# A ring of two for the leading parts of the mixed inputs, the rest's product last, single fillers, and new queues, in an adaLN + RWKV + MoE kernel

## What was changed

`mixed_h` has two buffers in place of three, used in turn by k, v and r of chunk after chunk; `high` waits until the products that read the buffer two groups earlier are done. `lgT` lies in the space of `combT`, so `logits_out` waits for the products that read `combT`. In `up` the product with the rest of the input (`h2_l`) comes last, and only it waits for the rest; `logits` is split in the same way. `fill` issues one product after a wait on a semaphore that is given with it; there are ten in place of six. The PSUM banks of projections and up products are dealt anew, and the queues of TensorE, VectorE and ScalarE are in a new order (GpSimd's queue is written out, in the order that it had).

```diff
-        mixed_h = sb("mixed_h", [P, 3, KH, CH], F32R)
+        mixed_h = sb("mixed_h", [P, 2, KH, CH], F32R)
...
+        combT_at = -(-nc.sbuf_base // 32) * 32
         combT = sb("combT", [P, CH], F32R)
-        lgT = sb("lgT", [2 * E, CH])
+        lgT = nc.alloc_sbuf_tensor_at("lgT", [2 * E, CH], F32, offset=combT_at)
...
             def logits_out(c):
                 ac.wait_ge(lgT_mm, c.n + 1)
+                wait(ac, comb_mm, NP * c.n)
...
             def high(c, w):
-                i = SPLIT.index(w)
+                q = len(SPLIT) * (c.n - SPLIT_FROM) + SPLIT.index(w)
                 ac.wait_ge(mixed_done, 3 * KH * c.n + KH * (w + 1))
-                nc.scalar.activation(mixed_h[:, i, :, :], mixed[:, w, :, :], ACT.Identity).then_inc(high_done, 1)
+                if q >= 2:
+                    before = SPLIT[(q - 2) % len(SPLIT)]
+                    ac.wait_ge(kvr_mm, 3 * KH * (SPLIT_FROM + (q - 2) // len(SPLIT)) + KH * (before + 1))
+                nc.scalar.activation(mixed_h[:, q % 2, :, :], mixed[:, w, :, :], ACT.Identity).then_inc(high_done, 1)
...
             def logits(c):
-                pe.wait_ge(h2lo_done, c.n + 1)
+                pe.wait_ge(norm2.h_done, KH * (c.n + 1))
...
                 for kc in range(KH):
                     nc.tensor.matmul(cb[0:2 * E, :], gw_hl[:, kc, :], h2_h[:, kc, :],
                                      start=(kc == 0), stop=False, skip_group_check=True)
+                pe.wait_ge(h2lo_done, (c.n + 1))
+                for kc in range(KH):
                     last = nc.tensor.matmul(cb[0:E, :], gw_hl[:, kc, 0:E], h2_l[:, kc, :],
                                             start=False, stop=(kc == KH - 1), skip_group_check=True)
...
                 if i == 0:
-                    pe.wait_ge(h2lo_done, c.n + 1)
+                    pe.wait_ge(norm2.h_done, KH * (c.n + 1))
...
-                for w, rhs in ((w_up_h, h2_h), (w_up_h, h2_l), (w_up_l, h2_h)):
+                for w, rhs in ((w_up_h, h2_h), (w_up_l, h2_h), (w_up_h, h2_l)):
                     for kc in range(KH):
+                        if n == 2 * KH and i == 0:
+                            pe.wait_ge(h2lo_done, (c.n + 1))
...
-            def fill(bank, n):
-                if n == 4:
-                    pe.wait_ge(x1_done, 2)
-                for _ in range(n):
-                    nc.tensor.matmul(bank[:, :], ident[:, :], w_nat[:, K, :, :].rearrange("p a h -> p (a h)"),
-                                     start=True, stop=True)
+            def fill(bank, s, value):
+                pe.wait_ge(s, value)
+                nc.tensor.matmul(bank[:, :], ident[:, :], w_nat[:, K, :, :].rearrange("p a h -> p (a h)"),
+                                 start=True, stop=True)
...
             project(c0, (0,))
             project(c0, (1,))
             project(c0, (2,))
+            turn1(c1, 0)
+            turn1(c1, 1)
+            turn_square(O)
             project(c0, (3,))
             modulate_rest()
             project(c0, (4,))
             turn_gates()
             project(c0, (5,))
-            turn_square(O)
-            turn1(c1, 0)
-            turn1(c1, 1)
+            fill(yo[0], gateT_done, 1)
+            fill(yo[0], gateT_done, 1)
+            fill(yo[0], gateT_done, 1)
+            fill(yo[0], gateT_done, 1)
             project(c1, (0,))
             project(c1, (1,))
             attn(c0, 0)
             attn(c0, 1)
             project(c1, (2,))
             project(c1, (3,))
-            fill(yo[1], 4)
-            fill(yo[1], 1)
+            fill(yo[1], x1_done, 2)
+            fill(yo[1], x1_done, 2)
+            fill(yo[1], x1_done, 2)
+            fill(yo[1], x1_done, 2)
+            turn2(c0, 0)
+            turn2(c0, 1)
             project(c1, (4,))
             project(c1, (5,))
-            turn2(c0, 0)
-            turn2(c0, 1)
+            fill(yo[1], x1_done, 2)
             turn1(c2, 0)
+            turn1(c2, 1)
             logits(c0)
-            turn1(c2, 1)
             up(c0, 0)
...
```

More of the change, by code:

```diff
@@ L153, in adaln_rwkv_moe @@
             (3, 0, 1, 2, 3, 0),
[L154 to L159, removed]
+            (2, 3, 3, 1, 0, 3),
+            (0, 2, 1, 0, 0, 3),
+            (3, 3, 0, 3, 1, 1),
+            (0, 1, 3, 2, 0, 1),
+            (1, 3, 2, 0, 0, 3),
+            (2, 3, 0, 2, 1, 0),
         )
         UP_BANK = (
[8 rows of a table removed]
[8 rows of a table added]
         )
@@ L384, in rstd, with rstd1, rstd2 @@
                                         ).then_inc(norm.rstd_done, 1)
[L386 to L391, removed]
+            @of_chunk
+            def rstd1(c):
+                rstd(norm1, c)
+            @of_chunk
+            def rstd2(c):
+                rstd(norm2, c)
+            c0, c1, c2, c3, c4, c5, c6, c7 = (chunk(n) for n in range(NC))
+            rstd1(c0)
+            rstd1(c1)
+            rstd2(c0)
+            rstd1(c2)
+            rstd2(c1)
+            rstd1(c3)
+            rstd2(c2)
+            rstd1(c4)
+            rstd2(c3)
+            rstd1(c5)
+            rstd2(c4)
+            rstd1(c6)
+            rstd2(c5)
+            rstd1(c7)
+            rstd2(c6)
+            rstd2(c7)
         @block.scalar
@@ L667, in _ @@
             normalise2(c0, 3)
+            state_exponentials(c1, 1, 0)
+            state_exponentials(c1, 1, 1)
+            affine2(c0, 0, 0)
+            affine2(c0, 0, 1)
             normalise1(c2, 0)
@@ L714, in _ @@
             state_exponentials(c2, 0, 1)
+            high(c2, 1)
+            state_falls(c2, 1, 0)
+            state_falls(c2, 1, 1)
             state_exponentials(c2, 1, 0)
-            part_mix(c2, 2, 1)
             state_exponentials(c2, 1, 1)
+            comb_out(c0)
+            add_bias(c2, 2)
+            add_bias(c2, 3)
             normalise2(c1, 0)
@@ L825, in _ @@
             state_exponentials(c4, 0, 0)
+            normalise2(c3, 2)
             state_exponentials(c4, 0, 1)
             normalise2(c3, 3)
+            add_bias(c4, 2)
+            add_bias(c4, 3)
+            affine2(c3, 0, 0)
+            affine2(c3, 1, 0)
             state_falls(c4, 1, 0)
@@ L976, in _ @@
             part_mix(c7, 2, 0)
+            part_mix(c7, 2, 1)
             silu(c5, 2)
+            high(c7, 0)
+            high(c7, 1)
+            silu(c5, 3)
             gap_out(c5)
@@ L1543, in _ @@
             up(c5, 0)
+            up(c5, 1)
+            up(c5, 2)
+            logits(c5)
+            turn1(c7, 0)
             project(c6, (4,))
             project(c6, (5,))
-            up(c5, 1)
-            logits(c5)
-            turn1(c7, 0)
-            up(c5, 2)
             turn1(c7, 1)
             up(c5, 3)
+            turn_logits(c5)
             up(c5, 4)
-            turn_logits(c5)
+            up(c5, 5)
             attn(c6, 0)
             attn(c6, 1)
+            up(c5, 6)
             project(c7, (0,))
-            up(c5, 5)
             project(c7, (1,))
-            up(c5, 6)
+            turn_comb(c5)
             up(c5, 7)
-            turn_comb(c5)
+            spread_comb(c5, 1)
             up(c5, 8)
-            spread_comb(c5, 1)
+            spread_comb(c5, 2)
             up(c5, 9)
-            spread_comb(c5, 2)
-            project(c7, (2,))
             spread_comb(c5, 3)
             spread_comb(c5, 4)
+            project(c7, (2,))
             project(c7, (3,))
-            down(c5, 0)
             turn2(c6, 0)
             turn2(c6, 1)
+            down(c5, 0)
             down(c5, 1)
+            logits(c6)
+            up(c6, 0)
             project(c7, (4,))
+            turn_logits(c6)
             project(c7, (5,))
-            up(c6, 0)
             up(c6, 1)
-            logits(c6)
             up(c6, 2)
@@ L2084, in _ @@
             scan_max(c1, 1)
+            seed_mean(c1)
+            gain(c1, 1)
+            mix(c1, 2, 0)
+            mix(c1, 2, 1)
             measure1(c2, 2)
-            gain(c1, 1)
             measure1(c2, 3)
@@ L2122, in _ @@
-            route(c0, 4, 5)
+            mix(c2, 0, 1)
+            route(c0, 1, 2)
+            offset(c1, 1)
+            gate_up(c0, 0)
+            route(c0, 2, 3)
+            low(c2, 0)
+            route(c0, 3, 4)
+            measure1(c3, 0)
+            seed_max(c2)
+            share_value(c1, 0)
+            route(c0, 4, 5)
+            share_value(c1, 1)
+            weight_low(1)
             scan_mean(c1, 0)
+            scan_mean(c1, 1)
             route(c0, 5, 6)
-            scan_mean(c1, 1)
@@ L2126, in _ @@
[L2126 removed]
+            gate_up(c0, 1)
             out_mean(c1, 0)
             route(c0, 6, 7)
[L2129 removed]
+            seed_weight(c2)
+            out_mean(c1, 1)
             route(c0, 7, 8)
[L2131 removed]
+            scan_max(c2, 0)
+            out_mean(c1, 2)
             gain(c2, 0)
+            receive(c1)
             route(c0, 8, 9)
[L2134 removed]
+            mix(c2, 1, 0)
             route(c0, 9, 10)
[L2136 removed]
@@ L2137, in _ @@
```

(218 more changed lines are left out.)

742 lines of the change are left out of this document (346 added, 396 removed), and 16 rows, old and new, of the table UP_BANK.

## The program it belongs to

```python
# x: (4, 1024, 256); sa, ca, ga, sb, cb, gb: rows of silu(c) @ wmod, one set for each batch
h = layernorm(x) * (1 + ca) + sa
x_prev = shift_by_one_token(h)
xk, xv, xr = (x_prev + (h - x_prev) * tm for tm in (tmk, tmv, tmr))     # the mixed inputs
k, v, r = xk @ Wk.T + bk, xv @ Wv.T + bv, xr @ Wr.T + br
wkv = scan_over_tokens(k, v, time_decay, time_first)                    # running max, weight, mean
x = x + ga * ((sigmoid(r) * wkv) @ Wo.T + bo)

h = layernorm(x) * (1 + cb) + sb
logits = h @ gate_w.T                                                   # 8 experts, top 2, softmax
y = sum_e comb[:, e] * ((silu(h @ Wg[e]) * (h @ Wu[e])) @ Wd[e]) + shared expert
x = x + gb * y
```

## Where the time went without the edit

| | |
|---|---|
| time, median of 3 | 370.11 us (369.86 to 370.26) |
| the profiled execution's own time | 367.78 us |
| its span | 365.9 us |
| TensorE busy | 340.5 us (93%) |
| VectorE busy | 329.5 us (90%) |
| ScalarE busy | 281.6 us (77%) |
| mean granted TensorE clock | 0.986 |

### Profiler output for the unedited kernel

One profiled execution on the slowest core, in us unless ns is written; L12 is line 12 of the kernel. 1 busy time (PEld: TensorE's weight loads), 2 busy tenths in 40 slices (PEclk: granted clock), 3 DMA queues, 4 the chain that ended last, 5 costly groups with the idle time before them and its releaser, 6 DMA issues.

```text
span 365.9 us, 4947 instructions
## 1 busy us (share of the span) xinstructions
PE 340.5 (93%) x1541; PEld 260.2 (71%) x1541; DVE 329.5 (90%) x630; ACT 281.6 (77%) x460; POOL 45.3 (12%) x75
## 2 busy tenths in 40 slices
PE   4895996997999999999999999899999999999996
PEld 1462543685777878687877888688878788788785
DVE  5799799899998999999999999999999999983663
ACT  3799799967978589968999799948997599534241
POOL 4200050000240024003020104002110100010000
PEclk9998798999999999999999999999999999999999
DMA  8931020000003000230003000320001001000101
GB/s 272 282 123 45 2 100 0 0 3 0 1 2 115 1 2 0 63 97 2 0 2 115 0 4 0 86 74 0 1 2 58 0 2 57 3 0 0 59 0 57
DMA packets 16257, 14.89 MB, mean 41 GB/s; under 512 B 4782, under 2 KB 15208, under 8 KB 16232
## 3 DMA queue, kind: packets, MB, share of 16 engines
q1 hardware_dynamic: 16200, 14.58, 13.3%
q10 hardware_dynamic: 32, 0.01, 0.0%
HBM read 10.38 MB, written 4.21 MB: 40 GB/s over the span
## 4 chain that ended last, share of the span: by engine, by line
PE 58%; DVE 16%; ACT 12%; issue 8%; POOL 4%; DMA 1%; DVEq 0%; ACTq 0%; SPq 0%; POOLq 0%
PE mm L1221 25%; PE mm L1152 8%; PE yo L1172 6%; PE yo L1249 5%; DVE state L1709 3%; PE yo L1262 2%; ACT n_xn L399 2%; PE tp L1056 2%; PE mm L1138 2%; DVE mixed L1654 2%; DVE state L1688 2%; PE yo L1279 1%; PE cb L1233 1%; ACT mixed L460 1%; POOL n_ve L372 1%
## 5 line engine op out<-in xcount | busy, mean ns | idle before, releaser
L1249 PE MATMUL yo<-WdG,act 128*128 128x256 f32 x240 | 53.5, 380 | 1.1 <-DVE act L1896 1.1
L1221 PE MATMUL mm<-h_h,w_up_h 128*128 128x512 f32 x160 | 53.9, 418 | 0.6 <-ACT pool_g L524 0.6
L1249 PEld LDWEIGHTS yo<-WdG,act 128*128 128x128 f32 x240 | 45.0, 190 | 8.0 <-DVE act L1896 2.1
L1221 PE MATMUL mm<-h_h,w_up_l 128*128 128x512 f32 x160 | 50.3, 395 | 0.0
L1221 PE MATMUL mm<-h_l,w_up_h 128*128 128x512 f32 x160 | 50.3, 395 | 0.0
L372 POOL TENSOR_TENSOR n_ve<-n_mv,small 128x4 f32<-128x4 f32 x16 | 10.5, 655 | 278.5 <-DVE n_mv L1631 278.5
L1654 DVE SCALAR_TENSOR_TENSOR mixed<-hT,cols,mixed 128x512 f32<-128x512 f32 x48 | 34.9, 739 | 3.0 <-ACT mixed L460 2.8
L1221 PEld LDWEIGHTS mm<-h_l,w_up_h 128*128 128x128 f32 x160 | 30.1, 188 | 7.4
L1221 PEld LDWEIGHTS mm<-h_h,w_up_l 128*128 128x128 f32 x160 | 30.0, 188 | 7.3
L460 ACT ACTIVATE mixed<-hT,rest 128x512 f32<-128x512 f32 x48 | 32.7, 717 | 0.9
L1221 PEld LDWEIGHTS mm<-h_h,w_up_h 128*128 128x128 f32 x160 | 28.6, 190 | 6.7 <-ACT pool_g L524 1.1
(11 more groups left out here) (190 smaller groups left out, 749.0 us busy)
## 6 DMA issues: line engine op xcount, KB each, us to landing
x_in<-in_L_attn_x_dram SPq DMA_DIRECT2D x8, 512.0 KB, 4.7
out_dram<-pool_x SPq DMA_DIRECT2D x5, 512.0 KB, 3.1
gate_rows<-gate_dram SPq DMA_DIRECT2D x4, 384.0 KB, 4.8
pool_x<-in_L_wmod_dram SPq DMA_DIRECT2D x2, 512.0 KB, 6.0
out_dram<-x_third SPq DMA_DIRECT2D x2, 512.0 KB, 3.0
pool_x<-in_L_wmod_dram SPq DMA_DIRECT2D x2, 256.0 KB, 4.0
pool_g<-in_L_ffn_Wg_dram SPq DMA_DIRECT2D x2, 256.0 KB, 5.0
pool_g<-in_L_ffn_Wu_dram SPq DMA_DIRECT2D x2, 256.0 KB, 4.5
```

Of the source, the lines that this page charges most:

```text
L1221: last = nc.tensor.matmul(mm[UP_BANK[c.n][i]][:, :], w[:, kc, gu, e * P:(e + 1) * P], rhs[:, kc, :], start=(n == 0), stop=(n == 3 * KH - 1))
L1249: last = nc.tensor.matmul(dst, act[:, e, t * P:(t + 1) * P], WdG[:, e, :], start=(e == 0), stop=(e == NB - 1))
```

## Timing with the edit

Run time went down by 1.4%.

The changed kernel takes 363.47 us (median of 4, 362.79 to 364.99) beside 370.19 us of the kernel before; the ratio is 0.9857, with a 95% interval of 0.9818 to 0.9896. An execution more than 1.5% above the fastest of its own kernel counts as slow and is left out of the ratios, but not out of the medians. The medians differ by 6.7 us; the ratio answers to 5.3 us, and in the three later jobs the kernel before took 368.34 to 368.56 us, so the gain is better put at 5 to 5.5 us. The profiled execution took 362.79 us and spans 360.8 us, 5.1 us less than the span before. The executions of the kernel before differ more among themselves than those of the changed one, so the two traces are used for where the time lies, and medians of one job (one sitting on one chip, with the kernel before beside the others) for how much it is.

A forecast was written before the change was run, and what follows sets the result against it. TensorE and VectorE were taken to bound the kernel together where the bulk of the change acts. Terms of 2 + 1 + 0.5, or 3.5 us, taken as about 3, gave 367.0 us, between 362.5 and 372.0.

The forecast's parts named there:

- the largest term: Front, second chunk's first eight TensorE products: about 2 us of their slow 6.60 us expected back, on the path.
- the late product with the rest: Logits: four of six products start before the rest is there; the 1.9 us wait shrinks by an estimated 1 us.
- The slow products of the second chunk: Eight TensorE products taking 6.60 us after a 4.55 us wait; four new fillers ahead, about 2 us expected back.
- TensorE's waits for normalised rows: TensorE's waits for normalised rows total 3.2 us; 0.5 us of gain counted for them.
- The gain given back behind the front: VectorE full from 80 to 100 us, so part of the front's gain is lost there; 3.5 us taken as about 3.
- The ring of two: Buffers of leading parts: reuse costs nothing visible, since the reused buffer was read two groups earlier, long before.
- The way to the other side: Several of eight chunks: VectorE's routing or scans too late for TensorE, about 0.5 us each, giving 373 us; slower 0.28.

## Looking back

### Why the prediction was right, and what in it was not

The forecast was 367.0 us, 3.1 us below the kernel before; the measured 363.47 us lies in its range of 362.5 to 372.0 and on its side. The gain is 6.7 us by the two medians, but the kernel before ran faster in the later jobs, by which it is 5 to 5.5 us. The mechanism of the largest term held. That the sum came as near as it did is in part luck: it counted 1 us for the late product with the rest, which gave nothing of its own in the new queues, and nothing for the later chunks, which gave some 2 us.

**The main cause** is the work ahead of the first up product, the first 65 us of the kernel before. With the three queues up to there taken from the changed kernel, the four fillers among them, and everything else left as it was, the kernel took 364.74 us where the kernel before took 368.43 in the same job: 3.7 us. The changed kernel, with the product with the rest put back in the middle (which changes nothing that can be measured in the time), took 362.97 us there, 5.5 us in all. Everything but those queues changed, with the old ones up to the first up product, gave 2.4 us (366.0). The parts taken alone add up to 6.1 us beside the 5.5 of the whole. Put on one after the other, they are 2.4 us for everything but the front of the queues, 1.7 for the new order of the front without its fillers (364.33), and 1.4 for the four fillers. The 95% intervals of the ratios of neighbouring steps overlap, so the sizes are good to about a microsecond; the two halves each differ from the kernel before beyond their intervals. What in the new order gives the 1.7 us was not taken apart.

**The slow products of the second chunk: right in mechanism, and roughly in size.** The prediction put 2 us on eight products that ran at half clock after TensorE had waited 4.55 us. In the changed kernel they take 3.70 us in place of 6.60. Without the four fillers it waits 5.63 us, the clock reads 0.52, the lower of the two levels (1.2 and 2.4 GHz), for 38 to 44 us, and they take 6.24 us; the median rises by 1.4 us (364.33 beside 362.97). The traces come nearer to the 2 us. From its first projection to its first up product the kernel without the four fillers takes 48.24 us (the first two rows); with them, and with three buffers in place of two, it takes 46.15 us in a trace that starts as late and has a clock of 1.00 (the last two).

```profile
16.81 5.32 PE L1161 MATMUL mm<-mixed,WT 128*128 128x512 f32 x12
...
65.05 0.63 PE L1248 MATMUL mm<-h_h,w_up_h 128*128 128x512 f32 x2
```

```profile
16.79 5.32 PE L1158 MATMUL mm<-mixed,WT 128*128 128x512 f32 x12
...
62.94 0.63 PE L1245 MATMUL mm<-h_h,w_up_h 128*128 128x512 f32 x2
```

The Trainium skill, "TensorE: Matmul & The Clock Gate", section "HAM oscillation — how this bites in real kernels", says that a TensorE which waits between bursts falls back to its lower clock and begins the next burst there; the wait of 5.63 us and the 6.24 us behind it agree.

**What the prediction did not see is that the fillers alone do not hold the gain.** Put alone into the old queues, they made the eight products fast (3.70 us), yet the median fell by 0.4 us only (368.17 beside 368.56); with four more around the logits it was 368.05 us beside 368.34. The means over all executions fell by 1.6 and 2.2 us. In both cases five executions of twelve came to 363.8 to 365.3 us, about the time that the new front alone gave in all of its four (364.45 to 365.72), and seven, at a lower mean clock, stayed at 367.6 us and above. In the traces of two of these seven the clock is low elsewhere, first in the sixteen products at 15 to 24 us, ahead of every added filler, and again near 92 us. The whole change does not avoid it either: its own trace has a low stretch between 10 and 16 us and 0.83 between 24 and 34 us. But there little waits for it. The columns are busy time of PE, PEld, DVE, ACT and POOL, then granted clock, DMA share, GB/s. First the kernel before, with a row of ScalarE's timeline behind it, then the changed one:

```profile
36.00:42.00 6.00, 6.00 (x8) 2.38 (x8) 5.42 (x6) 3.69 (x7) 0.00 (x0) 0.54 0.01 3
62.00:66.00 4.00, 3.71 (x12) 2.44 (x13) 3.65 (x8) 3.24 (x7) 0.00 (x0) 0.57 0.00 0
```

```profile
42.31 0.69 ACT L451 ACTIVATE kv<-mm,cols 128x512 f32<-128x512 f32 x1 [2.13 <-PE mm L1138]
```

```profile
24.00:34.00 10.00, 8.80 (x38) 4.95 (x38) 9.47 (x19) 9.97 (x18) 0.00 (x0) 0.83 0.01 2
...
36.00:42.00 6.00, 6.00 (x18) 2.75 (x17) 6.00 (x8) 6.00 (x12) 0.00 (x0) 1.00 0.20 61
62.00:66.00 4.00, 3.61 (x18) 2.43 (x17) 4.00 (x9) 3.97 (x6) 0.00 (x0) 1.00 0.00 0
```

Before, ScalarE was busy 3.69 of 6 us while the slow products ran, with one wait of 2.13 us for them, and 3.24 of 4 at the logits. After, VectorE and ScalarE are full in both stretches, and also nearly so (9.47 and 9.97 of 10) where TensorE is slow now. Two more traces have a still lower clock from 24 to 34 us: first the changed kernel with the product with the rest back in the middle, then the old queues with eight fillers, with a row of VectorE's timeline.

```profile
24.00:34.00 10.00, 10.00 (x35) 5.83 (x35) 9.47 (x19) 9.97 (x18) 0.00 (x0) 0.66 0.01 2
```

```profile
24.00:34.00 10.00, 10.00 (x42) 6.47 (x41) 7.04 (x19) 7.26 (x13) 0.00 (x0) 0.66 0.01 3
```

```profile
32.38 0.28 DVE L1997 COPY gateT<-yo 24x128 f32<-24x128 f32 x1 [2.07 <-PE yo L1348]
```

At the same 0.66 VectorE and ScalarE are nearly full in the new queues. In the old queues they idle, and VectorE waits 2.07 us for TensorE. In the new queues the time from the first projection to the first up product is 46.15 us at a clock of 1.00 from 24 to 34 us (with three buffers), 46.25 at 0.83 and 46.53 at 0.66 (with the rest back in the middle), so the low clock there costs at most 0.4 us. These are readings of single executions; no run moved the low clock alone.

**The late product with the rest: the term of 1 us was wrong in this kernel.** Put back in the middle, it left the time at 362.97 us, with a wait of 0.2 us. The wait of 1.9 us at the logits did go away, but because the new queues have the rest all but ready when the logits come. With the old queues up to the first up product and all else changed, the term was there: the logits began at 60.91 us in place of 62.29 and the up products 1.0 us sooner. Two parts of a change that take away the same wait were counted as if each did it alone.

**TensorE's waits for normalised rows: 0.5 us was too much.** They are 3.0 us in total after 3.2.

**The gain given back behind the front: wrong, and the largest miss.** The prediction took some of 3.5 us off because VectorE is full from 80 to 100 us. It is just as full there now (20.00 of 20), and yet with the new front alone the time from the first up product to the end is 301.6 us beside 301.2 before, with a stretch of low clock in it (0.72 from 88 to 94 us). The new queues and banks behind the front then took off 1.9 us more in the traces: 299.3 us in the changed kernel, 299.7 with the old front and 299.4 without the fillers. Of the 1.9 us, 0.7 is idle time of TensorE (10.0 us after 10.6 before) and 1.2 its busy time. Some 0.4 us of that is the low clock of the old front, which reached to 66 us: the first pair of up products took 1.05 us there and 0.63 in the changed kernel. Which part of the new order, or of the banks, gives the rest stays open. The sum of the prediction had no term for the later chunks, since it saw TensorE and VectorE busy for 95% of the time and more there and took the rest as not to be won.

**The ring of two costs nothing: right, as far as it can be seen.** With three buffers the changed kernel took 363.31 us beside 363.47; its four executions range from 361.56 to 365.04 us, so a cost of a microsecond would not show.

**The way to the other side,** later chunks that lose 0.5 us each because VectorE's work comes too late for TensorE, **did not come about:** together they became 1.9 us shorter (301.2 to 299.3 us).

It also stays open in which executions the old queues keep their clock: one and the same kernel, with eight fillers, took 364.5 us in one execution and 369.6 in another.

### What to carry to other kernels

Read the low clock of TensorE together with the engines beside it: here it cost some 2 us where ScalarE waited for the slow products, and at most 0.4 us where VectorE and ScalarE stayed nearly full. Judge fillers by many executions, and with the order of the work around them: in the old queues seven executions of twelve kept a mean clock of 0.981 with the fillers in. Where two parts of a change remove one wait, count it once.

### What the runs showed of the hardware that was not expected

Executions of one kernel on one core differ by the clock that TensorE was granted. Over the three later jobs the kernel before took 365.9 to 367.2 us at a mean clock of 0.99, 368.1 to 369.6 at 0.981 and 371.1 to 372.8 at 0.968. So a median of a few executions can move by a microsecond or two with the mix; it was 370.19, 368.43, 368.56 and 368.34 us in the four jobs.

The mean clock of the records is not all of it. The changed kernel with three buffers had one execution of 365.04 us at a recorded clock of 1.00, and two of 361.56 and 362.11 us at 0.999. The trace of the first says 1.00 from 10 to 16 us, and yet four transposes there take 1.11 us; in the trace of the changed kernel the same four take 0.66 us. Its timeline, then that of the changed kernel, then the window of the first:

```profile
11.51 1.11 PE L1076 MATMUL tp<-ident,n_xn 128*128 128x128 f32 x4
```

```profile
10.53 0.66 PE L1079 MATMUL tp<-ident,n_xn 128*128 128x128 f32 x4
```

```profile
10.00:16.00 6.00, 6.00 (x24) 4.15 (x23) 4.48 (x18) 3.46 (x6) 0.69 (x2) 1.00 1.11 294
```

The record misses a slow stretch at the start. The kernel before's trace has one too: four transposes at 9.81 us take 1.12 us at a recorded clock of 1.00. The Trainium skill, "TensorE: Matmul & The Clock Gate", section "Seeing it yourself", warns that the recorded clock events are not always reliable, and these rows agree. The duration of a known product says more than the column.
